# Second layer norm of a gated decoder layer: both inverse roots in one GpSimd power, the expert input scaled and shifted from the residual

### What does this kernel compute?

```python
def _layernorm(x, axis=-1, eps=1e-05):
    m = jnp.mean(x, axis=axis, keepdims=True)
    v = jnp.var(x, axis=axis, keepdims=True)
    return (x - m) / jnp.sqrt(v + eps)

x = x + jnp.tanh(g_xattn[0]) * xattn(_layernorm(x), ctx_512, ...)
xt = _layernorm(x)                                   # z: what the router sees
idx = argmax(softmax(xt @ Wr + br)); gates = max(softmax(...))
mu, var = mean(xt), var(xt)                          # second norm, of the normed value
xn = (xt - mu) * rsqrt(var + 1e-5) * ln_g + ln_b     # what the expert sees
x = x + jnp.tanh(g_ffn[0]) * gates * (relu(xn @ W1[idx] + b1[idx]) @ W2[idx] + b2[idx])
```

### What was edited?

The three values for each token, 1/sqrt(v + e), the factor of the second norm and the shift, are kept in a tile with two buffers. With r = (v + e)^-1/2, the factor before was (v r^2 + e)^-1/2, applied to z, which is r (x - mean); now one power of four columns gives r and (v + e^2/(1 + e))^-1/2. The two factors agree but for the constant (1 + e)^-1/2, since v + e (v + e) = (1 + e)(v + e^2/(1 + e)); it is folded into `ln_g` once. VectorE makes both sums, and later, at slot 3, the shift (minus mean times factor). ScalarE reads the residual instead of z. So z's next writer waits for the transpose of z and no longer for the expert input of the sequence before.

```diff
--- before.py
+++ after.py
@@ -100,7 +100,6 @@
         before = sb("before", [P, P], BF16)
         ones_bf = sb("ones_bf", [P, P], BF16)
         half_neg = sb("half_neg", [P, 2 * NT])
-        eps2 = sb("eps2", [P, 2])
         wpack = sb("wpack", [P, 5 * C + E])
         w_q = wpack[:, 0:3 * C].rearrange("p (j c) -> p j c", j=3)
         w_v = wpack[:, 3 * C:4 * C]
@@ -164,7 +163,7 @@
         iota = sb("iota", [P, 32])
         st6z = sb("st6z", [P, 2, 6])
         mvz = sb("mvz", [P, 2, 2])
-        rs = sb("rs", [P, 4, 2])
+        rs = sb("rs", [P, 2, 3, 2])
         z = sb("z", [P, 2, C])
         zT = sb("zT", [P, T])
         logit = sb("logit", [P, 2, E])
@@ -277,6 +276,7 @@
         s_io = sem("iota_made")
         s_zst = sem("ffn_stats_step")
         s_zr = sem("ffn_rstd_step")
+        s_zb = sem("ffn_shift_done")
         s_z = sem("z_done")
         s_zTp = sem("z_transposed")
         s_zT = sem("zT_copied")
@@ -454,8 +454,7 @@
             pool.memset(before[:], 1.0).then_inc(s_cst, 1)
             pool.memset(half_neg[:], -0.5).then_inc(s_cst, 1)
             pool.memset(ones_bf[:], 1.0).then_inc(s_cst, 1)
-            pool.memset(eps2[:], EPS).then_inc(s_cst, 1)
-            pool.wait_ge(s_cst, 6)
+            pool.wait_ge(s_cst, 5)
             pool.affine_select(out=ident[:], in_=ident[:], compare_op=ALU.not_equal, fill=1.0, base=0,
                                pattern=[[-1, P]], channel_multiplier=1).then_inc(s_cst, 1)
 
@@ -464,7 +463,7 @@
 
             pool.affine_select(out=before[:], in_=before[:], compare_op=ALU.is_gt, fill=0.0, base=0,
                                pattern=[[1, P]], channel_multiplier=-1).then_inc(s_cst, 1)
-            pool.wait_ge(s_cst, 9)
+            pool.wait_ge(s_cst, 8)
             pool.tensor_copy(ident_bf[:], ident[:]).then_inc(s_cst, 1)
             def qq0(i):
                 return QQ[:, i].rearrange("p y n t -> p (y n t)").bitcast(F32)
@@ -534,19 +533,9 @@
 
             def ffn_norm(b):
 
-                n0 = 5 * b
-                pool.wait_ge(s_zst, 3 * b + 3)
-                pool.tensor_tensor(rs[:, 0, :], rs[:, 0, :], half_neg[:, 0:2], ALU.pow).then_inc(s_zr, 1)
-                pool.wait_ge(s_zr, n0 + 1)
-                if not isinstance(b, int) or b >= 1:
-                    pool.wait_ge(s_xn, 2 * b)
-                pool.tensor_tensor(rs[:, 1, :], mvz[:, :, 1], rs[:, 0, :], ALU.mult).then_inc(s_zr, 1)
-                pool.wait_ge(s_zr, n0 + 2)
-                pool.tensor_tensor(rs[:, 1, :], rs[:, 1, :], rs[:, 0, :], ALU.mult).then_inc(s_zr, 1)
-                pool.wait_ge(s_zr, n0 + 3)
-                pool.tensor_tensor(rs[:, 1, :], rs[:, 1, :], eps2[:], ALU.add).then_inc(s_zr, 1)
-                pool.wait_ge(s_zr, n0 + 4)
-                pool.tensor_tensor(rs[:, 1, :], rs[:, 1, :], half_neg[:, 0:2], ALU.pow).then_inc(s_zr, 1)
+                pool.wait_ge(s_zst, 4 * b + 4)
+                both = rs[:, b % 2, 0:2, :].rearrange("p a t -> p (a t)")
+                pool.tensor_tensor(both, both, half_neg[:, 0:4], ALU.pow).then_inc(s_zr, 1)
 
             def record(b):
 
@@ -719,14 +708,14 @@
 
             def xn_norm(b):
 
-                act.wait_ge(s_zr, 5 * b + 5)
+                act.wait_ge(s_zb, b + 1)
                 if isinstance(b, int) and b == B - 1:
                     act.wait_ge(s_sc[0], 32 * (b - 1))
                 elif not isinstance(b, int) or 1 <= b < B - 2:
                     act.wait_ge(s_sc[0], 32 * b)
                 for i in range(2):
-                    act.activation(rcd[:, buf(b), i, 0:C], z[:, i, :],
-                                   ACT.Copy, scale=rs[:, 1, i:i + 1]).then_inc(s_xn, 1)
+                    act.activation(rcd[:, buf(b), i, 0:C], x_sb[:, 2 * b + i, :], ACT.Identity,
+                                   bias=rs[:, b % 2, 2, i:i + 1], scale=rs[:, b % 2, 1, i:i + 1]).then_inc(s_xn, 1)
 
             def gate_exp(b):
                 act.wait_ge(s_rt, NRT * b + 2)
@@ -775,6 +764,7 @@
                 if not first:
                     relu(j - 1, (n + 1) % 2)
 
+            act.wait_ge(s_wp, 5)
             act.wait_ge(s_ew, 32)
             act.wait_ge(s_slot, 2)
             copy_weights(0, 0)
@@ -850,6 +840,7 @@
             dve.tensor_tensor(bvs[:], bv_col[:, 0:1], bv_col[:, 1:2], ALU.add).then_inc(s_bvs, 1)
             dve.tensor_scalar(w_p, w_p, tanh_g[:, 0:1], None, ALU.mult).then_inc(s_wp, 1)
             dve.tensor_scalar(bp_bc, bp_bc, tanh_g[:, 0:1], None, ALU.mult).then_inc(s_wp, 1)
+            dve.tensor_scalar(ln_g, ln_g, (1 + EPS) ** -0.5, None, ALU.mult).then_inc(s_wp, 1)
             dve.wait_ge(s_bvs, 1)
             dve.tensor_copy(bvs_w[:], bvs[:, 0:1].to_broadcast([P, P])).then_inc(s_bvs, 1)
             stats(2)
@@ -931,7 +922,7 @@
                                   .rearrange("p (u c) -> p u c", u=2), xb[:], ALU.add).then_inc(s_x1, 1)
 
             def ffn_stats(b):
-                at = 3 * b
+                at = 4 * b
                 dve.wait_ge(s_x1, b + 1)
                 for i in range(2):
                     ins = dve.bn_stats(st6z[:, i, :], x_sb[:, bass.ds(2 * b + i, 1), :].rearrange("p o c -> p (o c)"))
@@ -941,16 +932,23 @@
                     ins = dve.bn_aggr(mvz[:, i, :], st6z[:, i, :])
                 ins.then_inc(s_zst, 1)
                 dve.wait_ge(s_zst, at + 2)
-                dve.tensor_scalar(rs[:, 0, :], mvz[:, :, 1], EPS, None, ALU.add).then_inc(s_zst, 1)
+                if b >= 2:
+                    dve.wait_ge(s_xn, 2 * (b - 1))
+                for i, add in enumerate((EPS, EPS * EPS / (1 + EPS))):
+                    dve.tensor_scalar(rs[:, b % 2, i, :], mvz[:, :, 1], add, None, ALU.add).then_inc(s_zst, 1)
 
             def z_norm(b):
 
-                dve.wait_ge(s_zr, 5 * b + 1)
-                if not isinstance(b, int) or b >= 1:
-                    dve.wait_ge(s_xn, 2 * b)
+                dve.wait_ge(s_zr, b + 1)
+                if b >= 1:
+                    dve.wait_ge(s_zTp, b)
                 for i in range(2):
                     dve.tensor_scalar(z[:, i, :], x_sb[:, bass.ds(2 * b + i, 1), :].rearrange("p o c -> p (o c)"),
-                                      mvz[:, i, 0:1], rs[:, 0, i:i + 1], ALU.subtract, ALU.mult).then_inc(s_z, 1)
+                                      mvz[:, i, 0:1], rs[:, b % 2, 0, i:i + 1], ALU.subtract, ALU.mult).then_inc(s_z, 1)
+
+            def fold_mean(b):
+                dve.scalar_tensor_tensor(out=rs[:, b % 2, 2, :], in0=mvz[:, :, 0], scalar=-1.0, in1=rs[:, b % 2, 1, :],
+                                         op0=ALU.mult, op1=ALU.mult).then_inc(s_zb, 1)
 
             def logits(b):
                 dve.wait_ge(s_lgp, b + 1)
@@ -1041,6 +1039,8 @@
                         pad_keys(b + 2)
                     if prev and k == 3:
                         normalise(2 * b - 1)
+                    if prev2 and k == 3:
+                        fold_mean(b - 2)
                     if prev2 and k == 4:
                         logits(b - 2)
                     if p1a and k == 5:
@@ -1163,7 +1163,7 @@
 
         @block.tensor
         def _(pe):
-            pe.wait_ge(s_cst, 10)
+            pe.wait_ge(s_cst, 9)
             pe.wait_ge(s_w, 16 * len(weights))
             for i in range(4):
                 ins = pe.transpose(pb(7)[0:TC, P * i:P * i + P], ctx_sb[:, i, :], ident[:])
```

### What does the profiler show before the change?

The page is one execution under the profiler, slowest core; times in us unless marked ns, Lnnn a source line. Parts: engine busy times, 40 slices in busy tenths (PEclk is TensorE's granted clock), DMA queues, the critical chain, the costliest instruction groups (busy, mean ns, idle before and its releaser), DMA issues.

```text
span 308.6 us, 6535 instructions
## 1 busy us (share of the span) xinstructions
PE 224.2 (73%) x2047; PEld 158.4 (51%) x2047; DVE 233.4 (76%) x664; ACT 154.4 (50%) x275; POOL 149.9 (49%) x239
## 2 busy tenths in 40 slices
PE   0893634666698999889879888888552049999990
PEld 0461423334365655656546555655231039999980
DVE  2899998998979799899999999753536505766660
ACT  1682504102666555747547546698221028777750
POOL 5389580113524355447645565598546202444542
PEclk9999585957999999999999999999855559999996
DMA  6935699675025060611713410049700631333310
GB/s 178 138 38 153 160 178 337 151 147 158 27 68 114 18 161 6 152 28 39 171 25 94 106 39 2 7 129 335 226 34 34 172 78 54 90 105 93 85 29 10
DMA packets 26753, 32.15 MB, mean 104 GB/s; under 512 B 4657, under 2 KB 20598, under 8 KB 26625
## 3 DMA queue, kind: packets, MB, share of 16 engines
q1 hardware_dynamic: 24640, 28.05, 37.7%
q0 software_dynamic: 1504, 3.17, 3.1%
q10 hardware_dynamic: 576, 0.53, 0.7%
HBM read 20.96 MB, written 11.23 MB: 104 GB/s over the span
## 4 chain that ended last, share of the span: by engine, by line
DVE 45%; DMA 15%; PE 15%; issue 11%; SPq 6%; POOL 5%; DVEq 2%; ACT 0%; POOLq 0%; ACTq 0%
DVE top L893 16%; PE ps_all L1437 3%; DMA K<-kc_scr 3%; DMA probs<-xs_scr 3%; DVE K L799 3%; DMA xs_scr<-rcd,slot 2%; PE ps_all L1446 2%; DMA QQ<-q_scr 2%; DVE w L839 2%; POOL xs_scr L562 2%; DVE xh L822 1%; DMA xs_scr<-zrow 1%; DVE M L907 1%; DMA m_scr<-shift 1%; DVE rec L920 1%
## 5 line engine op out<-in xcount | busy, mean ns | idle before, releaser
L893 DVE TENSOR_REDUCE top<-ps_all 128x8 f32<-128x512 f32 x128 | 81.5, 681 | 8.9 <-PE ps_all L1226 8.7
L662 ACT ACTIVATE probs<-ps_all 128x1024 f32<-128x1024 f32 x64 | 65.4, 1024 | 29.3 <-PE ps_all L1252 28.9
L526 POOL TENSOR_SCALAR_AFFINE_SELECT probs<-probs 128x512 f32<-128x512 f32 x64 | 41.5, 654 | 38.7 <-ACT probs L662 38.7
L1225 PE MATMUL ps_all<-K,QQ 128*128 128x512 bf16 x64 | 26.7, 417 | 22.3 <-DVE top L893 12.8
L608 POOL DMA_INDIRECT out<-probs x23 | 22.6, 983 | 38.8 <-DVE probs L1142 37.2
L1127 DVE TENSOR_TENSOR probs<-ps_all,cols 128x512 f32<-128x512 f32 x23 | 15.9, 692 | 22.5 <-PE ps_all L1437 21.0
L1250 PE MATMUL ps_all<-QQ,K 128*128 128x256 bf16 x128 | 28.6, 277 | 4.1 <-DMA QQ<-m_scr 3.8
L492 POOL TENSOR_TENSOR w<-w 128x512 bf16<-128x512 f32 x12 | 16.6, 1385 | 29.6 <-DVE w L839 29.5
L1437 PE MATMUL ps_all<-probs,K 128*128 128x128 f32 x184 | 26.2, 289 | 0.0
L1251 PE MATMUL ps_all<-QQ,K 128*128 128x128 bf16 x128 | 25.0, 222 | 0.0
L1446 PE MATMUL ps_all<-w,probs 128*128 x184 | 24.2, 276 | 0.2 <-ACT probs L768 0.2
(11 more groups left out here) (189 smaller groups left out, 561.6 us busy)
## 6 DMA issues: line engine op xcount, KB each, us to landing
QQ<-q_scr SPq DMA_DIRECT2D x8, 512.0 KB, 5.1
q_scr<-w SPq DMA_DIRECT2D x16, 192.0 KB, 3.2
probs<-xs_scr SPq DMA_DIRECT2D x23, 129.0 KB, 2.0
QQ<-q_scr SPq DMA_DIRECT2D x8, 256.0 KB, 6.0
w<-in_w SPq DMA_DIRECT2D x1, 2048.0 KB, 9.4
k_scr<-w SPq DMA_DIRECT2D x8, 192.0 KB, 3.3
K<-k_scr SPq DMA_DIRECT2D x8, 192.0 KB, 2.9
x_sb<-in_x SPq DMA_DIRECT2D x4, 256.0 KB, 4.1
```

The source lines that it names most:

```text
L526: pool.affine_select(out=v, in_=v, compare_op=ALU.is_ge, fill=0.0, base=0, pattern=[[0, 4], [1, P]], channel_multiplier=-1).then_inc(s_sel, 1)
L662: act.activation(probs[:, k, :], pb(2 + 2 * (k % 2), 2), ACT.Exp).then_inc(s_exp, 1)
L893: dve.tensor_reduce(top[:, j, 8 * i:8 * i + 8], pb(at[i]).rearrange("p (g k) -> p g k", k=64), AX_X, ALU.max).then_inc(s_red, 1)
L1225: pe.matmul(b0, q2[:, P:T], k2, start=True, stop=True)
```

### What were the times without the change?

| what | before |
|---|---|
| median of 3 runs | 312.67 us |
| the profiled execution's own time | 310.41 us |
| its span in the profile | 308.6 us |
| VectorE (DVE) busy | 233.4 us, 76% of the span |
| TensorE matmuls (PE) busy | 224.2 us, 73% |
| ScalarE (ACT) busy | 154.4 us, 50% |
| GpSimd (POOL) busy | 149.9 us, 49% |

### What was predicted before the run?

VectorE was taken to set the pace up to about 190 us, then a chain of waits through all engines and record scatters. 1.5 + 0.8 - 0.6 gave at most 1.7 us slower, taken as 0.6: 313.2 us, range 310.4 to 315.6.

### What happened to the run time?

Slower: a run takes 1.2% more time than it did.

The changed kernel takes 315.98 us in the median of 19 runs (312.76 to 320.82), the kernel before 311.84 us (310.62 to 314.58, 19 runs). The ratio is 1.0118, with a 95% interval of 1.0094 to 1.0143: 1.2% slower, 3.7 us on 311.84. The ratio leaves out three slow executions of the changed kernel (318.02 to 320.82 us). The profiled execution has a span of 313.7 us, against 308.6 us.

The account below looks back on a forecast made before the run.

Parts of the forecast that it names:

- a sum of at most 1.7 us: Whole kernel: 1.5 us VectorE work plus 0.8 us wider power and second sum, less 0.6 us for z operations leaving the path.
- 1.28 us less GpSimd work in each sequence: GpSimd: masks and records go earlier, VectorE is freed from sharing; half a microsecond in each of eight sequences, 308 us.
- VectorE's added work: New sum and shift on VectorE: 0.3 us for both in each of five sequences of the saturated stretch, 1.5 us.
- part of the work would find idle time: Part of the VectorE work finds idle time, so 0.6 us slower was taken instead of 1.7 us at most.
- The wider power where VectorE waits for it: Sequences 5 and 7: z comes 0.3 us later; with the second sum about 0.4 us each, 0.8 us together.
- The lost wait: Sequence 6: z no longer waits 2.5 us for sequence 5's expert input; only two z operations, 0.6 us, leave the path.
- ScalarE's operations: The scalar engine's two operations were said to keep their size, with no time added.

### Why the forecast fell short

The forecast was 313.2 us, a loss of 0.6 us (312.67 and 0.6 make 313.3) and within 1% in the likeliest case, from a sum of at most 1.7 us. The change cost 3.7 us (ratio 1.0118, 1.0094 to 1.0143). A loss of over 1% had been given a chance of 0.13. The median of 315.98 us lies just above the stated range, which ended at 315.6; the ratio on 311.84 us gives 315.5. The reading that the kernel gets no faster by taking work from GpSimd was right; the size was too small, and the main reason is a step that pointed the wrong way. That the measured time came out at the edge of the range is not to the credit of the sum, which had neither of the two largest costs found below.

**The main cause: the causal mask of GpSimd now lands between VectorE's two z operations.** The forecast had counted 1.28 us less GpSimd work in each sequence as neutral or as a relief, since it would free VectorE from sharing with that engine. The runs showed the opposite. The removed chain, GpSimd's four operations of the second root behind the first power, had been a shield: while its tiny operations ran beside z, z took its 0.59 us a pair, and the 0.64 us mask came only after. Without it the mask begins as soon as ScalarE's exponential releases it, and z's second operation ends 0.08 us behind the mask: 1.07 us a pair in sequences 1 to 4, 1.00 in 5. Where VectorE sets the pace, in the intervals of sequences 1 to 3, that costs 0.46 us each, 1.4 us together: the full interval was 21.01 us, and 20.56 us with the changed kernel's record copy and mask held back until z was done. In sequence 4 it cost nothing (16.29 us, and 16.30 us with copy and mask held back), and what sequence 5 loses did not show at its end either, as told below. With copy and mask held back, the changed kernel had pairs of 0.60 us and fell from 1.0118 to 1.0064 (1.0027 to 1.0102) of the kernel before, about 1.7 us and half the loss (an estimate from the two intervals: 0.3 to 3.1 us); its profile lost 2.3 us in the three full intervals, 1.4 us of it by the collision and the rest by TensorE's clock.

The Trainium skill, "SBUF — State Buffer", section "Who interferes with whom", says that GpSimd and a VectorE operation in a 2-port mode contend for one shared pair of ports, and that whichever starts first holds it for its whole instruction while the other blocks. The trace agrees for the mask: 0.75 us for an operation of 0.34, ended 0.08 us after the mask. It agrees for the record copy of 0.39 us too: z's first operation started 0.07 us behind it, took 0.40 us instead of 0.33 and also ended 0.08 us after it. It does not agree for GpSimd's power: with the wide power split into two, z's first operation ran wholly beside the second power of 0.74 us and took its 0.33 us. The recorded start is not the moment that decides: z's second operation started 0.04 us ahead of the mask where it waited, and 0.10 us ahead where it did not. No run here shows that z is in such a mode.

**In sequences 1 to 4 it needs two parts of the change at once.** With the chain taken out and the power widened, but no VectorE operation added, the mask came 0.43 us after z had started, the pair took 0.63 to 0.67 us and the kernel 1.0034. With one more sum ahead of the power, which puts z 0.07 us later, the mask came 0.36 us after, the pair took 1.07 us. The sum delays z and not the exponential that releases the mask; those 0.07 us decide who is first. In sequence 5 the pair took 1.00 us with the chain out and no sum added. The times did not show this step: 1.0034 (0.9998 to 1.0069) without the sum and 1.0046 (1.0023 to 1.0069) with it, although the profile of the second had 2.2 us more in the three full intervals. So the collision is shown in the traces, and its price in time rests on the kernel with copy and mask held back.

**In the profiles, about a microsecond of it goes through TensorE's clock.** The forecast had no term for it. In the changed kernel's interval from sequence 1 to 2, 21.67 us instead of 20.15, about 0.6 us is as in the other intervals and the rest goes with the granted clock. TensorE's wait behind the padding of the keys was 1.25 us, where it had been 0.98 us. The kernel after, the row of that wait:

```profile
138.21 0.38 PE L1225 MATMUL ps_all<-K,QQ 128*128 128x512 bf16 x1 [1.25 <-DVE top L884]
```

And its stretches of 2 us around it (length, busy us of PE, PEld, DVE, ACT and POOL, clock, DMA share, GB/s):

```profile
138.00:140.00 2.00, 1.55 (x11) 1.00 (x12) 1.97 (x9) 0.03 (x1) 0.45 (x1) 1.00 0.00 0
140.00:142.00 2.00, 1.74 (x11) 0.75 (x10) 1.90 (x8) 1.02 (x1) 0.77 (x1) 0.55 0.00 0
142.00:144.00 2.00, 2.00 (x22) 1.09 (x21) 2.00 (x5) 0.70 (x3) 1.70 (x4) 0.60 0.19 66
144.00:146.00 2.00, 1.95 (x34) 1.39 (x33) 1.24 (x3) 1.24 (x2) 2.00 (x5) 1.00 0.27 82
```

Some 2 us after that wait the clock goes from 2.4 to 1.2 GHz for most of 4 us. With copy and mask held back it stayed at 2.4 GHz, and the wait at 0.99 us. In the stretch of the three full intervals a fall happened once in each of the four profiles in which these waits were 1.25 us long, at one of three such waits, and in none of the five whose waits were 0.98 to 1.23 us. The Trainium skill, "TensorE: Matmul & The Clock Gate", Part 1, says that the engine's clock is gated by how busy it has been. The trace agrees in that it fell only where the wait had grown; that the longer wait is the cause is a reading of nine profiles, not a run of its own.

**VectorE's added work: too high.** The forecast took 0.3 us for the second sum and the shift in each full sequence. They measured 0.12 to 0.14 us: the kernel before with the added work alone had full intervals of 20.54 us instead of 20.41, and took 1.0025 (0.9991 to 1.0060). The 440 ns row that the estimate came from holds a wait for GpSimd, not the operation's own size. The forecast then cut its sum from 1.7 to 0.6 us because part of the work would find idle time; no run tested that cut by itself.

**The wider power where VectorE waits for it: right.** VectorE's wait for it went from 0.77 to 1.09 us in sequence 7, the 0.3 us that was foreseen.

**The lost wait: right in kind, too large.** The forecast gave back 0.6 us at sequence 6, z's two operations leaving the path, and took 0.4 us in sequence 5. From the residual sum of sequence 5 to that of 7 the profiles had 27.33 us before, 26.46 and 26.24 us with the change. Most of this is not the lost wait. The stretch from the end of sequence 5's expert input to the reciprocal that follows the transposes of the attention output, in the kernel before, in the kernel with the chain out that keeps the old wait, and in the changed kernel (columns as above):

```profile
221.99:225.46 3.47, 1.80 (x6) 1.00 (x6) 1.31 (x9) 0.83 (x2) 1.65 (x5) 0.50 0.02 7
222.26:225.11 2.85, 1.09 (x6) 0.62 (x6) 1.40 (x9) 0.83 (x2) 0.40 (x1) 1.00 0.01 4
226.06:228.46 2.40, 1.10 (x6) 0.62 (x6) 0.95 (x7) 0.83 (x2) 0.39 (x1) 1.00 0.00 0
```

In the profile before, TensorE was at 1.2 GHz here and its matmuls were busy for 1.80 us instead of 1.10: 0.7 us is the clock. The lost wait is the 0.4 us by which the transposes of z follow sooner on the expert input, 0.80 us instead of 1.18; the gate operation, now beside the record copy, takes 0.38 us instead of 0.22 and eats a part. With the old wait kept and the clock at 2.4 GHz the whole stretch from sequence 5 to 7 took 26.09 us. What sequence 5 loses, 0.8 us in its interval, did not show at sequence 7, since the expert input of sequence 5 waits for a scatter that lands 18.2 us after the residual sum of sequence 5 in both kernels (17.5 to 18.5 us in the variants).

**ScalarE's operations: not the same size.** They went from 391 to 482 ns. The Trainium skill, "ScalarE: Activation LUTs", section "What ACT_TABLE_LOAD costs", says that each operand read through a per-partition pointer adds about 93 ns; the trace agrees, with 91 ns for the added bias. It matters where the gate operation waits for them: 0.1 us at sequence 6 and 0.04 us at sequence 7. The latter is a small part of the 0.6 us by which the way from the last residual sum to the block count grew (8.93 to 9.54 us).

**What stays open.** With copy and mask held the kernel was still at 1.0064 (1.0027 to 1.0102), 2.0 us, but its profile shows only 0.2 us more from the first residual sum to the block count. The added work alone measured 1.0025. The rest, about a microsecond, was not located: ahead of the first residual sum and in the expert phase the profiles differ by as much among themselves. The one profile of the kernel before carries 0.7 us of low clock at sequence 6, and of the others only that of the kernel with two powers has much of it (0.5 us); how often the kernel before carries it in its other executions is not known, and it may be a part of what is missing.

### What carries over to other kernels?

Work of an idle engine can shield another engine: before removing it, look at what that engine will start earlier, and what of the pace-setting engine runs at that moment. When a short operation of one shape spreads in duration (330 to 346 ns before, 334 to 776 after), look at the other engine's large operation that ends just ahead of it. Where such a collision is found, a wait that fixes the order (mask after z) is cheap to try; here it gave back about 1.7 of 3.7 us.

### What did the runs show of the hardware that was not expected?

A sum added on VectorE, which put the operations behind it 0.07 us later, lengthened another one by 0.41 us in each of sequences 2 to 4 and by as much or more in sequence 1, by turning round the order in which two engines came.

A GpSimd operation waits as well as makes wait: where z was in first, the mask took 0.73 us instead of 0.63. A later mask of the changed kernel started while VectorE was padding keys (157.11 to 158.64 us) and took 1.10 us instead of 0.64:

```profile
158.04 1.10 POOL L525 TENSOR_SCALAR_AFFINE_SELECT probs<-probs 128x512 f32<-128x512 f32 x1 [2.80 <-ACT probs L651]
```

Tiny VectorE operations pay the same toll: the gate operation, two elements a partition, took 0.39 us instead of 0.21 where the mask stood beside it, and the first sum 0.44 us instead of 0.17.

TensorE's clock fell to 1.2 GHz in the midst of the attention, after a wait only 0.27 us longer than the ones that it withstood in the kernel before.
